# Narrow attentions: score products over 128 rows split into products over two 64-row halves

**Profile.** One profiled execution on the slowest core, in us unless ns is written; L12 is line 12 of the kernel. 1 busy time (PEld: TensorE's weight loads), 2 busy tenths in 40 slices (PEclk: granted clock), 3 DMA queues, 4 the chain that ended last, 5 costly groups with the idle time before them and its releaser, 6 DMA issues.

```text
span 2124.3 us, 34438 instructions
## 1 busy us (share of the span) xinstructions
PE 1861.6 (88%) x12026; PEld 1431.4 (67%) x12026; DVE 946.5 (45%) x2428; ACT 912.3 (43%) x1936; POOL 170.4 (8%) x188
## 2 busy tenths in 40 slices
PE   2599998999789999999998799979999489957777
PEld 1588884666467777777776699955666267746666
DVE  3422325555434545454544322244554355544443
ACT  0234333555335655565555344424455145531111
POOL 0200011210000000000000200021110100020000
PEclk9899998999979999999999899999999799988999
DMA  5000001111100000000020000000110001010000
GB/s 213 1 1 1 0 1 38 47 47 27 72 1 4 3 0 2 2 2 0 2 82 10 14 1 1 0 21 21 31 31 12 23 24 29 21 60 1 1 0 21
DMA packets 30266, 46.10 MB, mean 22 GB/s; under 512 B 5045, under 2 KB 25545, under 8 KB 28505
## 3 DMA queue, kind: packets, MB, share of 16 engines
q1 hardware_dynamic: 30168, 44.78, 6.9%
HBM read 30.73 MB, written 1.05 MB: 15 GB/s over the span
## 4 chain that ended last, share of the span: by engine, by line
PE 78%; issue 7%; DVE 6%; ACT 4%; POOL 1%; DMA 1%; DVEq 0%; SPq 0%; ACTq 0%; POOLq 0%
PE probs_ps L638 13%; PE scores L1892 7%; PE probs_ps L1905 5%; PE mixed L1918 4%; PE scores L1290 4%; PE scores L626 4%; PE probs_ps L1254 4%; PE probs_ps L1257 3%; PE scores L628 3%; PE scores L627 3%; PE mixed L1270 3%; PE scores L1893 3%; PE scores L1234 3%; PE scores L1236 3%; PE misc L1879 2%
## 5 line engine op out<-in xcount | busy, mean ns | idle before, releaser
L638 PEld LDWEIGHTS probs_ps<-w_down,shared 128*128 128x128 f32 x2560 | 310.7, 198 | 19.4 <-issue 5.7
L638 PE MATMUL probs_ps<-w_down,shared 128*128 128x128 f32 x2560 | 312.9, 281 | 10.2 <-DVE shared L787 10.2
L799 DVE SCALAR_TENSOR_TENSOR x<-probs_ps,comb,x 128x128 f32 (+1 forms) x384 | 108.1, 344 | 409.3 <-PE probs_ps L638 408.9
L1466 DVE TENSOR_REDUCE attn_neg_max<-scores 128x4 f32<-128x1024 f32 (+1 forms) x192 | 216.7, 1132 | 135.7 <-PE scores L1236 97.2
L878 ACT ACTIVATE shared<-scores,l_small 128x512 f32<-128x512 f32 x256 | 170.9, 692 | 180.4 <-PE scores L628 179.3
L1599 ACT ACTIVATE shared<-probs_ps 128x512 f32<-128x512 f32 (+1 forms) x384 | 195.6, 560 | 112.0 <-PE probs_ps L1257 108.5
L2054 ACT ACTIVATE shared<-scores,wide_neg_max 128x384 f32<-128x384 f32 x256 | 147.8, 577 | 148.4 <-DVE wide_neg_max L1989 148.4
L626 PE MATMUL scores<-attn_q,attn_k_own 128*128 128x512 f32 x384 | 165.3, 430 | 49.7 <-DVE shared L787 40.0
L1989 DVE TENSOR_REDUCE wide_neg_max<-scores 128x1 f32<-128x384 f32 x256 | 141.9, 557 | 147.9 <-PE scores L1893 142.5
L1257 PE MATMUL probs_ps<-attn_q,attn_k_own 128*128 128x256 f32 (+1 forms) x768 | 193.2, 362 | 0.0
L1892 PE MATMUL scores<-attn_work 64*128 64x256 f32 x512 | 174.5, 424 | 0.0
(11 more groups left out here) (231 smaller groups left out, 2888.1 us busy)
## 6 DMA issues: line engine op xcount, KB each, us to landing
attn_k_own<-attn_work SPq DMA_DIRECT2D x192, 64.0 KB, 2.0
w_up<-in_l_up SPq DMA_DIRECT2D x6, 1024.0 KB, 7.8
w_down<-in_l_down SPq DMA_DIRECT2D x4, 1024.0 KB, 11.0
attn_work<-in_l_mask SPq DMA_DIRECT2D x8, 512.0 KB, 3.9
attn_ctx<-in_ctx_t SPq DMA_DIRECT2D x24, 128.0 KB, 2.6
attn_w<-in_l_w SPq DMA_DIRECT2D x1, 2048.0 KB
xnt<-in_ctx_t SPq DMA_DIRECT2D x1, 1024.0 KB, 5.9
y<-in_l_memory SPq DMA_DIRECT2D x1, 1024.0 KB
```

Of the source, the lines that this page charges most:

```text
L638: ins = nc.tensor.matmul(k.probs_ps[:, e % 2, t * P:(t + 1) * P], k.shared[:, e % 2, f * CW + t * P:f * CW + (t + 1) * P], k.w_down[:, e, ...
L1466: nc.vector.tensor_reduce(self.m.neg_max[:, qt, :, g], scores, AX.X, ALU.max, negate=True).then_inc(self.scores_drained.sem, 1)
```

**Timings so far.**

| what | value |
|---|---|
| measured time, median | 2129.25 us |
| span of the profiled execution | 2124.3 us |
| PE busy | 1861.6 us, 88% |
| PEld busy | 1431.4 us, 67% |
| DVE busy | 946.5 us, 45% |
| ACT busy | 912.3 us, 43% |
| the chain that ended last | PE 78%, issue 7%, DVE 6%, ACT 4% |
| L1236 products of pass 1, 256 of them | 140.5 us busy, 610 ns each |
| L1257 products of pass 2, 768 of them | 193.2 us busy, 362 ns each |
| L1257 weight loads | 144.5 us busy, 195 ns each |
| L1234 and L1254 masks (bf16, 512 columns) | about 0.39 us each |
| L1466 maximum of pass 1 over 1024 | 1222 ns each |
| L1599 exponential over 512 | 596 ns each |

**Reference program.**

```python
scores = jnp.einsum('bhqd,bhkd->bhqk', q, k) / sqrt(8)
scores = jnp.where(mask, -large, scores)
attn = jax.nn.softmax(scores, axis=-1)
ctx = jnp.einsum('bhqk,bhkd->bhqd', attn, v)
return ctx @ Wo + bo
```

**Change tried.** Every score product is cut to the 64 rows that hold the pair's two heads (`half(pair)`), in pass 1 and in pass 2. In both passes the loop order changes: the products of the two pairs, which use the two row halves and write different banks, now stand next to each other, and so do the two masks. In pass 2 the order becomes head 0 of pair 0, head 0 of pair 1, head 1 of pair 0, head 1 of pair 1. The causal pass 1 of the first tile, one product over four heads in one bank before, becomes two products of two heads in two banks, and VectorE's maximum reads both banks.

```diff
--- before.py
+++ after.py
@@ -1204,6 +1204,10 @@
         if not isinstance(n, int) or n >= 2:
             pe.wait_ge(*self.scores_drained(n - 1))
 
+    def half(self, pair):
+
+        return slice(2 * pair * Q32, 2 * (pair + 1) * Q32)
+
     def t_pass1(self, pe, b, s, use, g, qt):
 
         k, nc = self.k, self.k.nc
@@ -1216,26 +1220,23 @@
                 pe.wait_ge(*self.mask_q(b + 1))
         self.t_fill_scores(pe, n)
         q, keys = self.m.q[:, s, g, qt * P:(qt + 1) * P], self.m.k_own[:, s, g, :, :]
-        if self.kind == "causal" and qt == 0:
-            out = k.scores[:, 2 * slot, :].rearrange("p (i s) -> p i s", i=GH)
-            nc.tensor.matmul(out, k.ident_bf[:], spread(k.masks_causal[:, 0, 0, 0:P], 1, GH), start=True, stop=False)
-            nc.tensor.matmul(out, q, keys[:, :, 0:P], start=False, stop=True).then_inc(self.scores_full.sem, 1)
-            return
-        if self.kind == "causal":
+        seen = P if self.kind == "causal" and qt == 0 else S
+        hidden = slice(seen - P if self.kind == "causal" else 0, seen)
+        outs = [k.scores[:, 2 * slot + pair, 0:2 * seen].rearrange("p (i s) -> p i s", i=2) for pair in range(2)]
+
+        def scores(pair, first):
+            r = self.half(pair)
+            return nc.tensor.matmul(outs[pair], q[r], keys[r, 2 * pair:2 * pair + 2, 0:seen], start=first,
+                                    stop=not first)
+
+        def mask(pair, first):
+            return nc.tensor.matmul(outs[pair][:, :, hidden], k.ident_bf[:], self.masks(s, 0, qt)[:, :, hidden],
+                                    start=first, stop=not first)
+
+        scores_first = hidden.start > 0
+        for step in (scores, mask) if scores_first else (mask, scores):
             for pair in range(2):
-                out = k.scores[:, 2 * slot + pair, :].rearrange("p (i s) -> p i s", i=2)
-                nc.tensor.matmul(out, q, keys[:, 2 * pair:2 * pair + 2, :], start=True, stop=False)
-                ins = nc.tensor.matmul(out[:, :, P:], k.ident_bf[:], self.masks(s, 0, qt)[:, :, P:], start=False,
-                                       stop=True)
-            ins.then_inc(self.scores_full.sem, 1)
-            return
-        for pair in range(2):
-            out = k.scores[:, 2 * slot + pair, :]
-            nc.tensor.matmul(out.rearrange("p (i s) -> p i s", i=2), k.ident_bf[:], self.masks(s, 0, qt),
-                             start=True, stop=False)
-            ins = nc.tensor.matmul(out, self.m.q[:, s, g, qt * P:(qt + 1) * P],
-                                   self.m.k_own[:, s, g, 2 * pair:2 * pair + 2, :].rearrange("p i s -> p (i s)"),
-                                   start=False, stop=True)
+                ins = step(pair, step is (scores if scores_first else mask))
         ins.then_inc(self.scores_full.sem, 1)
 
     def t_pass2(self, pe, b, s, g, kt):
@@ -1245,18 +1246,21 @@
             pe.wait_ge(*self.max_spread(16 * (b + 1)))
             if self.kind != "causal":
                 pe.wait_ge(*self.mask_k(b + 1))
+        seen = slice(kt * P, S) if self.kind == "causal" else slice(0, S)
+        outs = [k.probs_ps[:, pair, :].rearrange("p (i s) -> p i s", i=2) for pair in range(2)]
         for pair in range(2):
             n = 16 * b + 4 * g + 2 * kt + pair
             pe.wait_ge(*self.probs_drained(n - 1 if (g or kt) else 16 * b))
-            out = k.probs_ps[:, pair, :]
-            seen = slice(kt * P, S) if self.kind == "causal" else slice(0, S)
-            heads = out.rearrange("p (i s) -> p i s", i=2)
-            nc.tensor.matmul(heads[:, :, seen], k.ident_bf[:], self.masks(s, 1, kt)[:, :, seen], start=True,
+            nc.tensor.matmul(outs[pair][:, :, seen], k.ident_bf[:], self.masks(s, 1, kt)[:, :, seen], start=True,
                              stop=False)
-            for i in range(2):
-                ins = nc.tensor.matmul(heads[:, i, seen], self.m.k_own[:, s, g, 2 * pair + i, kt * P:(kt + 1) * P],
-                                       self.m.q[:, s, g, seen], start=False, stop=(i == 1))
-            ins.then_inc(self.probs_full.sem, 1)
+        for i in range(2):
+            for pair in range(2):
+                r = self.half(pair)
+                ins = nc.tensor.matmul(outs[pair][:, i, seen],
+                                       self.m.k_own[r, s, g, 2 * pair + i, kt * P:(kt + 1) * P],
+                                       self.m.q[r, s, g, seen], start=False, stop=(i == 1))
+                if i == 1:
+                    ins.then_inc(self.probs_full.sem, 1)
 
     def t_mix(self, pe, b, s, g):
 
@@ -1459,11 +1463,9 @@
         k, nc = self.k, self.k.nc
         n, slot = use
         dve.wait_ge(*self.scores_full(n + 1))
-        if self.kind == "causal" and qt == 0:
-            scores = k.scores[:, 2 * slot, :].rearrange("p (i s) -> p i s", i=GH)
-        else:
-            scores = k.scores[:, 2 * slot:2 * slot + 2, :].rearrange("p a (i s) -> p (a i) s", i=2)
-        nc.vector.tensor_reduce(self.m.neg_max[:, qt, :, g], scores, AX.X, ALU.max, negate=True).then_inc(self.scores_drained.sem, 1)
+        seen = P if self.kind == "causal" and qt == 0 else S
+        scores = k.scores[:, 2 * slot:2 * slot + 2, 0:2 * seen].rearrange("p a (i s) -> p a i s", i=2)
+        nc.vector.tensor_reduce(self.m.neg_max[:, qt, :, g].rearrange("p (a i) -> p a i", a=2), scores, AX.X, ALU.max, negate=True).then_inc(self.scores_drained.sem, 1)
 
     def v_split(self, dve, which, out, slot, n, nth):
```

**Outcome.** Slower: a run takes 1.9% more time than it did.

| | before | after |
|---|---|---|
| measured time, median | 2129.4 us (4 runs) | 2170.82 us (4 runs, 2169.95 to 2174.91) |
| ratio to before | | 1.0194, 95% interval 1.0174 to 1.0213 |
| span of the profiled execution | 2124.3 us | 2173.1 us (its own time 2174.91 us) |
| mean granted TensorE clock | 0.953 | 0.942 |
| step of the first attention, from one update of x to the next | 25.90 us | 26.84 us |

The account below looks back on a forecast made before the run. The prediction took TensorE to set the pace in the attention steps. Pass 1 and pass 2 added 0.06 x 192 + 0.2 x 192 = 50 us, less a tenth, so +45 us: 2174 us, range 2085 to 2225.

Parts of the forecast that it names:

- the switch at 0.25 to 0.29 us: Each visit in the attentions: going from 128 rows to 64 and back adds about 0.25 to 0.29 us.
- its last 0.07 us: Part of the row-change price per visit: 0.07 us added to 0.11 and 0.11 us for the transposes' late end.
- Overlap of 0.21 us a visit: Products of a visit: two streams of 512 columns shrink to one, saving about 0.21 us a visit, 80 us in all.
- Pass 1 at +0.06 us a visit: Pass 1, 192 visits: row change less overlap, plus a late second half, +0.05 to +0.1 us; 0.06 us used.
- Pass 2 at +0.2 us a visit: Pass 2, 192 visits: four products of 256 columns, each with its own load, leave little overlap: +0.2 us a visit.
- The tenth (5 us): All visits: a tenth off the 50 us, for steps where TensorE waits for ScalarE or VectorE anyway, leaving +45 us.
- The way to the other side: Both passes: cheap switch, nearly full overlap; 384 x 0.15 us less, about 2070 us; chance of any faster result 0.28.

**Why the prediction was right, and where a step of it failed.**

The forecast was 2174 us; the measured time is 2170.82, 1.94% over before. The total and the direction were right, the account of pass 2 was not, and several errors cancelled.

The main cause is what was forecast. Each visit (the scores of one group of heads and one tile, in either pass) now goes from masks over 128 rows to products over 64 rows and back, and that costs more than the overlap of the two halves brings. A visit took 0.93 us before and takes 0.96 us now. With halved products that never stand side by side, one round trip cost 0.27 to 0.28 us (a mask and its products took 0.75 us instead of 0.47), and the kernel took 2474.89 us, at a granted clock of 0.871 instead of 0.953. With the masks cut to 64 rows as well, so that no visit switches, a visit took 0.67 us instead of 0.96 and the kernel 2125.95 us, 45 us less than with the change; that kernel leaves out half of the mask rows and only shows the time. The forecast had put the switch at 0.25 to 0.29 us, from products over 64 rows next to transposes over 128 in the wide attention; its last 0.07 us had no row of its own. By the Trainium skill, TensorEngine Tiling (Array Packing), Key Properties, changing the tiling mode drains TensorE. The trace agrees in so far as each change of rows costs time, 0.28 us there and back; a drain itself is not a row of it.

The second cause is the order of the products, which the forecast did not price. With the order alone changed, and all products over 128 rows, the kernel took 2147.17 us, 17 us more than before. Halving the products on top of it added the other 24 us.

Overlap of 0.21 us a visit: right. Two products in different halves took 0.43 us together, as much as one alone. Without the switch a visit took 0.26 us less than before (0.67 instead of 0.93), so with masks over half the rows side by side as well, that is what it brings; the switch of 0.29 us takes it back and 0.03 us more.

Pass 1 at +0.06 us a visit, 11.5 us in all: the change in pass 1 alone took 2141.94 us, +11.5 us, but the agreement is luck. The 0.06 us was taken for every visit alike, and a usual visit grew by only 0.03 us. In the steady steps of that kernel eight visits cost 0.17 us in the first attention, nothing in the second and 0.73 us in the causal one. There, a visit to the first tile had been one mask and one product, and grew from 0.45 to 0.64 us. Part of the rest goes with the clock, which was granted at 0.946 instead of 0.953 over the run.

Pass 2 at +0.2 us a visit, because four weight loads leave little overlap: this is the step that failed. Pass 2's four products of 256 columns, each with its own weight load, took the same 0.43 us as pass 1's two; the loads of one half hide behind the other, and the visit grew by 0.03 us, not 0.2. Yet the change in pass 2 alone cost 36.4 us (2166.81 us), close to the 38 us forecast, by luck and for other reasons. In the new order both masks stand first, so the second mask waits for ScalarE's exponential of the second bank a whole product earlier than before, and ScalarE gets both banks late and together. The recorded idle time ahead of these masks that ends with ScalarE, weight loads and products added up, rose from 11.6 to 36.5 us with the whole change; with pass 2 alone changed it was 32.5 us, and 31.5 us with the order alone. ScalarE's own idle time ahead of its exponentials rose from 108.5 to 166.0 us. Since the order alone cost 17 us, more than half of pass 2's 36.4 us came with the halves, if the two costs add up: in the visits, in the products over 128 rows right behind them (a group of four took 0.55 us instead of 0.44), and in the starts and ends of the attentions, where the share of each was not separated.

The tenth (5 us) taken off for steps in which TensorE waits anyway: the wrong sign. Those steps got new waits instead. Over the last three batch elements of the three attentions, the recorded idle time of pass 2's masks that ends with ScalarE rose from 5.9 to 19.8 us. The last stretch of the causal attention, with pass 2 and no pass 1 between, is the plainest: its last three updates of y spread over 31.5 us instead of 24.4, though there the clock fell too.

The way to the other side, cheap switches and nearly full overlap in both passes, was half true: the overlap was full, the switch was not cheap.

The clock had no term. Over the run it was 0.953 before and 0.942 after, over the three attentions 0.97, 0.96 and 0.96 before and 0.95, 0.95 and 0.90 after, and in the last 26 us of the causal attention 0.69 instead of 1.00. In the steady steps, at full clock, a step grew by 0.94, 0.75 and 0.98 us in the three attentions; eight each would be 21 of the 41 us, so the remaining 20 lie in the starts and ends of the attentions, where lower clock and waits for ScalarE come together. By the clocks of the three attentions and their lengths TensorE spent about 50 us of them at the lower level before and about 95 us after, so the clock can account for at most 22 us of the whole, an estimate. How the 20 us divide was not separated, nor is it shown why the clock fell.

**What to carry to other kernels.**

Before packing two half-height products side by side, look at what stands between such groups: if it runs over all rows, each group pays a switch both ways (0.28 us here) against one product of 512 columns saved (0.21 us), and the products must outweigh it or the neighbours must be cut in halves too; whatever runs over all rows behind the group pays as well. Where two banks are handed over one by one, putting the products for both together also joins the two hand-overs into one; time the new order alone, with the products left whole, since it can take back what the overlap gives.

**What the runs showed of the hardware.**

Weight loads of 64 rows for one half run while the other half streams: four products of 256 columns, each with its load, took 0.43 us, the time of two of 512 columns. The Trainium skill, TensorEngine Tiling (Array Packing), Key Properties, has different tiles load and multiply in parallel, and the trace agrees.

A change of rows also shows in the products around it: four products over 128 rows, of 128 columns each, took 0.44 us to the next start between products over 128 rows, 0.55 us behind products over 64 rows, and 0.65 us between two groups of products over 64 rows.

A TensorE that counts as busy 99% of a stretch can still be granted less than the full clock: with halved products that never stand side by side, four changes of rows a visit, the stretch from 1550 to 1600 us, in the second attention, had 49.54 of 50 us busy at a clock of 0.64, that is for most of it at the lower of the two levels, 1.2 and not 2.4 GHz. In the kernel before, steady steps of the same attention (1521 to 1608 us, 84.51 of 87 us busy) ran at 1.00. The changes of rows alone do not settle it either: the same kernel ran at 1.00 from 464 to 516 us, with 51.98 of 52 us busy. What makes the difference is open. Recorded busy time is thus no sign of a full clock.
